# Sort operands with two tiles innermost instead of eight, and the last layer's gathered step spread over three pairs

## The diff under test

It has two parts. The operands of the sort, and the one-hots of the counts, are kept as pairs of tiles (`[.., 2]` innermost) with the pair's number outermost, where all eight tiles (or four) of a block or slot stood side by side. `iota_r` shrinks to two copies. The last layer's node one-hots are made for two groups at a time in the same way, for which the sorted sources are stored by block. In the last layer the one-hots of a gathered step are made by one comparison without the weight, ACT multiplies them by the weight, and the parts of a gathered step are placed at three successive pairs.

```diff
-        iota_r = sb("iota_r", [P, P, SORT_TILES], F16)
+        iota_r = sb("iota_r", [P, P, 2], F16)
...
+        def by_two(ap, n):
+            return ap.rearrange("p (a n j) -> p a n j", n=n, j=2)
...
-        at_slot = [sort_area(800 + 512 * k, 512).rearrange("p (r j) -> p r j", j=SORT_TILES) for k in range(2)]
+        at_slot = [by_two(sort_area(800 + 512 * k, 512), P) for k in range(2)]
...
-        fields = [ap.bitcast(F16).rearrange("p (f b j) -> p f b j", f=FIELDS, j=SORT_TILES)
+        fields = [ap.bitcast(F16).rearrange("p (f a b j) -> p f a b j", f=FIELDS, b=BLOCKS, j=2)
...
+            def numbers(first, n, times):
+
+                return iota_r[:, first:first + n, :].rearrange("p (o n) j -> p o n j", o=1).to_broadcast([P, times, n, 2])
...
-                V.tensor_tensor(at_block[u.slot], iota_r[:, 0:BLOCKS, :], unit_of(node_b, u).to_broadcast([P, BLOCKS, SORT_TILES]),
-                                ALU.is_equal).then_inc(s_blk, 1)
+                V.tensor_tensor(at_block[u.slot], numbers(0, BLOCKS, SORT_TILES // 2), unit_of(node_b, u, BLOCKS), ALU.is_equal)\
+                 .then_inc(s_blk, 1)
...
-                    V.tensor_copy(src_cell[:, cells], ps_fields[:, 0:BLOCKS])
+                    V.tensor_copy(src_cell.rearrange("p (b k) -> p b k", k=GROUPS)[:, :, bass.ds(u.group, 1)],
+                                  ps_fields[:, 0:BLOCKS].rearrange("p (b o) -> p b o", o=1))
...
                 for j in range(SORT_TILES):
-                    ins = T.matmul(ps_fields, at_slot[u.slot][:, :, j], fields[u.slot][:, :, :, j], start=False, stop=False,
+                    ins = T.matmul(ps_fields, at_slot[u.slot][:, j // 2, :, j % 2], fields[u.slot][:, :, j // 2, :, j % 2], start=False, stop=False,
...
-                    ins = T.matmul(to, one_p[g.slot][:, 0:P_NODE, j], one_b[g.slot][:, :, j],
+                    ins = T.matmul(to, one_p[g.slot][:, j // 2, 0:P_NODE, j % 2], one_b[g.slot][:, j // 2, :, j % 2],
...
                 def node_hots(b):
-                    V.tensor_tensor(node_hot[b % 2].rearrange("p (k n) -> p k n", n=P_NODE),
-                                    iota_w[:, 0:P_NODE].rearrange("p (o n) -> p o n", o=1).to_broadcast([P, GROUPS, P_NODE]),
-                                    src_slot[:, :, b, :].to_broadcast([P, GROUPS, P_NODE]), ALU.is_equal).then_inc(s_shot, 1)
+                    V.tensor_tensor(by_two(node_hot[b % 2], P_NODE), numbers(1, P_NODE, HALF),
+                                    by_two(src_slot[:, b, :], 1).to_broadcast([P, HALF, P_NODE, 2]), ALU.is_equal).then_inc(s_shot, 1)
...
+                def onehots(n):
+                    dve.wait_ge(s_tot, n + 1)
+                    dst_onehots(onehot[n % SLOTS][:, :], dst_rel, (CELL_STEPS + n) * TILES).then_inc(s_oh, 1)
...
                         n = Item(0, i + 1, SLOTS, SLOTS)
-                        window_onehots(n, CELL_STEPS)
                         same_sources(n, ps[0], CELL_STEPS)
...
+                            if i < 2:
+                                dst_hots(b + 1, i)
+                            if i == 2:
                                 dst_hots(b + 1, 2)
                                 dst_hots(b + 1, 3)
-                            if i == 3:
+                            if i == 4:
                                 node_hots(b + 1)
...
                     if t in TAIL3_AT:
                         turn(TAIL3_AT.index(t))
+                    if t - 2 in TAIL3_AT and TAIL3_AT.index(t - 2) + 2 < TAILS:
+                        onehots(TAIL3_AT.index(t - 2) + 2)
...
# ScalarE
+                def weigh_onehots(n):
+                    act.wait_ge(s_oh, 3 * G + n + 1)
+                    for j in range(TILES):
+                        tile = onehot[n % SLOTS][:, j * P:(j + 1) * P]
+                        e = (CELL_STEPS + n) * TILES + j
+                        ins = act.activation(tile, tile, ACT.Copy, scale=w_edge[:, e:e + 1])
+                    ins.then_inc(s_ohw, 1)
...
-                    if t in TAIL3_AT:
-                        turn(TAIL3_AT.index(t))
+                    if t in TAIL3_AT and TAIL3_AT.index(t) + 1 < TAILS:
+                        weigh_onehots(TAIL3_AT.index(t) + 1)
+                    if t - 1 in TAIL3_AT:
+                        copy_totals(Item(0, TAIL3_AT.index(t - 1), SLOTS, SLOTS), ps[2][:, 0:TILES * D])
+                    if t - 2 in TAIL3_AT and TAIL3_AT.index(t - 2) + 1 < TAILS:
+                        copy_from(TAIL3_AT.index(t - 2) + 1)
...
# TensorE
                     if t in TAIL3_AT:
-                        turn(TAIL3_AT.index(t))
+                        totals(TAIL3_AT.index(t))
+                    if t - 1 in TAIL3_AT:
+                        turn(TAIL3_AT.index(t - 1))
```

More of the change, by code:

```diff
@@ L264, in gnn_layers @@
         onehot = [sb(f"onehot{s}", [P, TILES * WINDOW]) for s in range(SLOTS)]
-        one_p = [sb(f"one_p{s}", [P, P, TILES], BF16) for s in range(SLOTS)]
-        one_b = [sb(f"one_b{s}", [P, BLOCKS, TILES], BF16) for s in range(SLOTS)]
+        one_p = [sb(f"one_p{s}", [P, TILES // 2, P, 2], BF16) for s in range(SLOTS)]
+        one_b = [sb(f"one_b{s}", [P, TILES // 2, BLOCKS, 2], BF16) for s in range(SLOTS)]
         wdst = sb("wdst", [P, TILES])
@@ L328, in sort_area @@
             return hT[:, SORT + o:SORT + o + n].bitcast(F16)
-        at_block = [sort_area(400 * k, 400).rearrange("p (b j) -> p b j", j=SORT_TILES) for k in range(2)]
-        at_slot = [sort_area(800 + 512 * k, 512).rearrange("p (r j) -> p r j", j=SORT_TILES) for k in range(2)]
-        in_four = sort_area(1824, 200).rearrange("p (b j) -> p b j", j=4)
-        in_two = [sort_area(2024 + 100 * k, 100).rearrange("p (b j) -> p b j", j=2) for k in range(2)]
+        def by_two(ap, n):
+            return ap.rearrange("p (a n j) -> p a n j", n=n, j=2)
+        at_block = [by_two(sort_area(400 * k, 400), BLOCKS) for k in range(2)]
+        at_slot = [by_two(sort_area(800 + 512 * k, 512), P) for k in range(2)]
+        in_four = by_two(sort_area(1824, 200), BLOCKS)
+        in_two = [by_two(sort_area(2024 + 100 * k, 100), BLOCKS) for k in range(2)]
         prior = sort_area(2224, 50)
-        half_sums = sort_area(2280, 200).rearrange("p (b j) -> p b j", j=SORT_TILES)
-        quarter_sums = sort_area(2480, 100).rearrange("p (b j) -> p b j", j=SORT_TILES)
+        half_sums = by_two(sort_area(2280, 200), BLOCKS // 2)
+        quarter_sums = by_two(sort_area(2480, 100), BLOCKS // 4)
         FIELD_COLS = FIELDS * BLOCKS * SORT_TILES // 2
-        fields = [ap.bitcast(F16).rearrange("p (f b j) -> p f b j", f=FIELDS, j=SORT_TILES)
+        fields = [ap.bitcast(F16).rearrange("p (f a b j) -> p f a b j", f=FIELDS, b=BLOCKS, j=2)
                   for ap in (hT[:, SORT + 2848:SORT + 2848 + FIELD_COLS], work[:, 0:FIELD_COLS])]
@@ L341, in gnn_layers @@
         w_kept = work[:, FIELD_COLS:FIELD_COLS + 3 * BLOCKS].bitcast(I32).rearrange("p (f b) -> p f b", f=3)
-        picked = sort_area(4848, 400).rearrange("p (b j) -> p b j", j=SORT_TILES)
+        picked = by_two(sort_area(4848, 400), BLOCKS)
         ranks = sort_area(5248, CELL_TILES // 2)
@@ L382, in gnn_layers @@
         dst_hot = [ap.bitcast(BF16) for ap in (aggT[:, O3:O3 + NCH * P // 2], work[:, 0:NCH * P // 2])]
-        src_slot = dst_slot.rearrange("p (k b o) -> p k b o", k=GROUPS, o=1)
+        src_slot = dst_slot.rearrange("p (b k) -> p b k", k=GROUPS)
         w_slot = dst_f[:, 0:CELL_COLS]
@@ L1264, in middle, with copy_from @@
                     act.activation(cell_term(q, 1), by_cell(row_sum[q % RING]), ACT.Copy).then_inc(s_mid, 1)
[L1266 to L1277, removed]
+                def weigh_onehots(n):
[5 more added lines that the diff above has]
+                    ins.then_inc(s_ohw, 1)
+                def copy_from(n):
+                    act.wait_ge(s_from, n + 1)
+                    act.wait_ge(s_tot, n + 1)
+                    act.activation(from_win[n % SLOTS], ps[1][:, :], ACT.Copy).then_inc(s_fromc, 1)
+                weigh_onehots(0)
+                copy_from(0)
+                for t in range(-2, LAYER_PAIRS + 3):
+                    if 0 <= t < LAYER_PAIRS:
                         middle(t)
@@ L1338, in _ @@
             link(V.tensor_copy(iota_f[:, :], iota_i[:, 0:WINDOW]))
-            V.tensor_copy(iota_r[:, :, :], spread(iota_i[:, 0:P], SORT_TILES))
+            V.tensor_copy(iota_r[:, :, :], spread(iota_i[:, 0:P], 2))
             V.tensor_scalar(iota_w[:, :], iota_i, 1.0, None, ALU.add)
@@ L1510, in make_terms, with unit_of @@
                 dve.wait_ge(s_lo, L * NC)
-            def unit_of(ap, u):
-                return ap[:, bass.ds(u.n * SORT_TILES, SORT_TILES)].rearrange("p (o j) -> p o j", o=1)
+            def unit_of(ap, u, n):
+                return by_two(ap[:, bass.ds(u.n * SORT_TILES, SORT_TILES)], 1).to_broadcast([P, SORT_TILES // 2, n, 2])
+            def numbers(first, n, times):
```

(64 more changed lines are left out.)

## The computation

```
edge_index = stack([src, dst])
h = relu(layernorm(x));  x = x + L0(h, edge_attr_64, src, dst)       # msg = (h@Wn)[src] * filter(edge_attr)
h = relu(layernorm(x));  x = x + L1(h, edge_index)                   # agg[dst] += h[src]; two products with batchnorm
h = relu(layernorm(x));  x = x + L2(h, src, dst)                     # norm of sqrt(deg[src]*deg[dst])
h = relu(layernorm(x));  x = x + L3(h, edge_index, edge_weight)

def L3(h, edges, w):
    dst, src = edges[0], edges[1]        # rows are fetched by src here, that is by the edge's dst, and summed by src
    msgs = bn_relu(h[src] @ W_prep + b_prep) * w[:, None]
    agg  = segment_sum(msgs, dst) / maximum(count(dst), 1)
    return bn_relu(concat([h, agg], 1) @ W_upd + b_upd)
```

## The kernel as it stood

| | before |
|---|---|
| median of 3 runs | 7550.92 us (7539.43 to 7557.44) |
| profiled execution, its own time | 7549.61 us |
| its span | 7547.7 us |
| PE busy | 5467.8 us (72%) |
| DVE busy | 4731.5 us (63%) |
| POOL busy | 4743.3 us (63%) |
| ACT busy | 3077.3 us (41%) |
| granted PE clock, mean | 0.763 of full speed |
| scatter of the last layer (POOL, x796) | 1617 ns each |
| unweighted one-hot of 512 elements (DVE, x789) | 681 ns each |

### One profiled run, no edit

How to read it: one execution, slowest core, us unless ns; L and a number is a source line. 1 busy time by engine, 2 the same in 40 slices (tenths; PEclk the granted TensorE clock), 3 DMA queues, 4 the chain that set the end, 5 groups by cost and what they waited for, 6 DMA issues and landing times.

```text
span 7547.7 us, 117063 instructions
## 1 busy us (share of the span) xinstructions
PE 5467.8 (72%) x29156; PEld 3743.5 (50%) x29174; DVE 4731.5 (63%) x14738; ACT 3077.3 (41%) x10168; POOL 4743.3 (63%) x3991
## 2 busy tenths in 40 slices
PE   3788888888887784777787567778856666666664
PEld 3444444444455653544432454444746666666663
DVE  7666666666666655444456544555557777777774
ACT  1333333333344435655554322222334444444442
POOL 3666666666677735777770577776046667767771
PEclk9877777777788866778896578898567777777775
DMA  1311111111112202222220322222123333333333
GB/s 45 115 40 39 40 40 40 40 39 40 40 45 48 47 20 63 63 63 61 59 56 25 80 65 64 63 61 49 29 42 41 40 38 44 42 41 42 43 42 105
DMA packets 415473, 376.94 MB, mean 50 GB/s; under 512 B 216187, under 2 KB 319879, under 8 KB 414701
## 3 DMA queue, kind: packets, MB, share of 16 engines
q0 software_dynamic: 215616, 129.75, 15.1%
q1 hardware_dynamic: 195408, 240.44, 9.9%
q10 hardware_dynamic: 3926, 0.89, 0.1%
HBM read 307.43 MB, written 63.33 MB: 49 GB/s over the span
## 4 chain that ended last, share of the span: by engine, by line
PE 40%; DVE 20%; DMA 15%; issue 11%; POOL 6%; ACT 5%; DVEq 1%; SPq 1%; POOLq 0%; ACTq 0%
DMA gath<-table,idx 13%; PE ps L2232 9%; PE ps L2196 8%; POOL gath L857 6%; PE ps L2471 5%; DVE aggT L1945 3%; DVE onehot L1935 3%; PE ps L2167 2%; PE ps L2182 2%; DVE stats_win L2006 2%; ACT aggT L1253 2%; PE ps L2270 2%; PE ps L2285 2%; PE ps L2288 1%; DVE cells_h L2016 1%
## 5 line engine op out<-in xcount | busy, mean ns | idle before, releaser
L857 POOL DMA_INDIRECT gath<-table,idx x3156 | 3362.1, 1065 | 1478.3 <-issue 1097.7
L917 POOL DMA_INDIRECT acc<-aggT,to_idx x796 | 1287.0, 1617 | 848.2 <-ACT aggT L1218 634.4
L2196 PE MATMUL ps<-onehot,gath 128*64 128x128 f32 x3184 | 546.5, 328 | 510.6 <-DMA gath<-table,idx 510.1
L2471 PE MATMUL ps<-aggT,onehot 128*128 128x128 f32 x1592 | 358.9, 397 | 577.8 <-DVE aggT L1945 577.8
L1740 DVE TENSOR_SCALAR work<-iota_w,hT 128x32 bf16<-128x32 f16 (+11 forms) x2400 | 578.4, 301 | 303.6 <-PE ps L2288 300.7
L2196 PEld LDWEIGHTS ps<-onehot,gath 128*64 128x64 f32 x3184 | 439.7, 166 | 570.4 <-DMA gath<-table,idx 567.5
L1075 ACT ACTIVATE hT<-ps 128x256 f32<-128x256 f32 x391 | 150.2, 384 | 1351.1 <-PE ps L2172 1351.1
L1153 ACT ACTIVATE cells_h<-ps 128x384 bf16<-128x384 f32 x1200 | 560.6, 481 | 286.7 <-PE ps L2270 284.6
L1728 DVE TENSOR_SCALAR hT<-hT,part_no 125x1280 bf16<-125x1280 f16 x240 | 136.9, 570 | 776.9 <-PE ps L2270 599.6
L2196 PE MATMUL ps<-onehot,hT 128*64 128x128 f32 x3128 | 512.3, 317 | 139.2 <-DVE hT L1633 104.5
L2471 PEld LDWEIGHTS ps<-aggT,onehot 128*128 128x128 f32 x1592 | 309.4, 289 | 600.4 <-issue 598.7
(11 more groups left out here) (326 smaller groups left out, 12166.3 us busy)
## 6 DMA issues: line engine op xcount, KB each, us to landing
hT<-cell_rows SPq DMA_DIRECT2D x240, 312.5 KB
gath<-table,idx POOLq DMA_INDIRECT x3156, 2.5
hT<-in_edge_attr SPq DMA_DIRECT2D x390, 128.0 KB
aggT<-cell_dst SPq DMA_DIRECT2D x100, 384.0 KB
acc<-zeros SPq DMA_DIRECT2D x104, 125.0 KB
acc<-aggT,to_idx POOLq DMA_INDIRECT x796, 3.2
table<-work SPq DMA_DIRECT2D x100, 125.0 KB
aggT<-acc SPq DMA_DIRECT2D x100, 125.0 KB
```

Source lines behind the costliest of these rows:

```text
L857: nc.gpsimd.indirect_dma_start(out=gath[g.slot][:, j * D:(j + 1) * D], out_offset=None, in_=table[L][:, :], in_offset=bass.IndirectOffsetO ...
L917: nc.gpsimd.indirect_dma_start(out=acc[j][:, :], out_offset=bass.IndirectOffsetOnAxis(ap=to_idx[g.slot][:, j:j + 1], axis=0), in_=total[g. ...
L2196: ins = T.matmul(to, rows[:, j * D:(j + 1) * D], onehot[slot][:, j * WINDOW:(j + 1) * WINDOW], start=(j == 0), stop=(j == TILES - 1))
L2471: ins = T.matmul(to[:, tile], onehot[n.slot][:, tile], same[n.slot][:, tile], start=True, stop=True)
```

## A guess before measuring

PE was taken to bound the sorting, then GpSimd's gathers; VectorE to lead the last layer. 230 us there plus 250 us here made 480 us less: 7,070 us, 8 in 10 between 6,920 and 7,210.

## Timing with the edit

New time over old: 0.902, so faster.

The kernel after takes 6814.2 us (median; 6794.41 to 6822.67) against 7554.2 us for the kernel before on the same chip, a ratio of 0.902 (0.8996 to 0.9044): 740 us less, where 480 us less, 7,070 us, was forecast. The profiled execution spans 6808.1 us.

What follows compares the result with a forecast made beforehand.

Steps and rivals of the forecast that it cites:

- both terms: First layer: 230 us less from the sorting steps; last layer: 250 us less; sum 480 us.
- its price for one matmul: First layer's sorting: a placing matmul of 500 columns, read 4 bytes apart, estimated at 0.4 us, from 1.06.
- Its way to a slower kernel: 4-byte columns cost PE like 16-byte ones, one-hots lose pace, ScalarE's 199 x 1.2 us delay pairs: 7,700 us; slower 0.03.
- 8.5 us for eight placing matmuls: First layer's sorting, before: eight matmuls at 1.06 us each take about 8.5 us of PE in three steps.
- the 5 us saved in three steps: First layer's sorting: PE's placing falls to 3.2 us for a unit of eight tiles, 5 us less in three steps.
- the pace of the sorting steps: First layer: 6.5 us a step now, about 5.75 expected, near 5.7 behind the sorting; 288 x 0.8 = 230 us.
- VectorE leads: Last layer: VectorE sets the pace, with four weighted one-hots and a burst of source comparisons per gathered step.
- 199 x 0.7 + 100 x 0.75 = 215 us: Last layer: work VectorE sheds, 0.7 us for each gathered step and 0.75 us for each block's node one-hots.
- 35 us for the spreading: Last layer: part of VectorE's 260 us wait for ScalarE won back over three pairs, less ScalarE's extra work; 35 us added.
- The prediction's term of 199 x 0.7 = 139 us: Last layer: one comparison of 0.68 us replaces four weighted one-hots of 0.347 us, 0.7 us less on VectorE per gathered step.
- the predicted rate: Last layer: node one-hots at the rate of the sort's comparisons, 0.95 us a block instead of 1.71.
- The ceiling: Last layer: GpSimd's four scatters at 1.6 us and their issue keep a step above 7.5 us, against 9.5 now.

## Review

### Why the prediction was wrong

The prediction was 480 us less, 7,070 us (6,920 to 7,210); the kernel after takes 6814.2 us against 7554.2 us, 740 us less. The direction held, both terms were too small (230 against 364 us in the first layer, 250 against 378 us in the last), and the time fell below the range.

**The main cause, first half: PE no longer reads the placed columns 16 bytes apart.** With that reading alone put back, DVE's writing left as it is (PE then places other values than it should, with the same operations), the kernel took 7160.2 us, 346 us more. The prediction named this, and its price for one matmul held: it put the matmul of 500 columns at 0.4 us instead of 1.06, and it measured 0.404. Its way to a slower kernel, that 4 bytes apart costs as much as 16, fell with it. That the moving columns pay and not PE's weights was seen with the fields alone stored 16 bytes apart again and the weights left in pairs: 1.06 us a matmul. The Trainium skill, Advanced Engine Details and Errata, Memory Cachelines, says that SBUF is read in lines of 16 bytes and that at least two hits on a line are needed for full speed. By that rule a column every 16 bytes has a line to itself and pays, and a column every 4 bytes does not; the trace agrees, 1063 against 404 ns, and a matmul of 512 columns that lie side by side takes PE 387 ns in the kernel before.

The prediction's 8.5 us for eight placing matmuls was too much, since it added up durations that overlap: eight in a row take 7.06 us in the chain of the kernel before. With 0.26 us of PE for one of them now, the 5 us saved in three steps come out all the same.

**The step that failed there was the pace of the sorting steps, 6.5 us before and 5.75 us after, summed as 0.8 us for each of 288 though the two differ by 0.75.** Both paces were mis-sized. The 6.5 us were counted from 1600 to 2200 us, past the end of the sorting at 2158 us; from 400 to 2150 us it is 6.73 us. The 5.7 us were 14 whole steps in 80 us of the stretch behind the sorting; from 2260 to 2640 us it is 272/4 steps, 5.59 us, and the sorting itself reached 5.44 us. The bound was named right (GpSimd issuing gathers), but not what it allows: four gathers at 1.053 us and 0.285 us of issue behind each are 5.35 us. The gathers of the kernel before, 1.115 us and 0.286 us, would give 5.60 us. In the stretch behind the sorting the same gathers take 1.111 us in the kernel after, as long as they took before (1.115 us in the sorting, 1.099 behind it). Why they are shorter in the sorting of the kernel after was not tried, and stays open. In sum 288 x (6.73 - 5.44) = 371 us, less 7 us that the steps behind the sorting lost, against 230.

**The main cause, second half: the gathered step of the last layer no longer runs as one burst inside one pair.** The prediction said that VectorE leads, and summed the work taken off it, 199 x 0.7 + 100 x 0.75 = 215 us, with 35 us for the spreading. This is the step that failed in kind: it is nearly the other way round. With the new schedule alone, all of VectorE's work put back, the kernel took 6850.2 us and the last layer's pairs 1518 us against 1860, 341 us less; the work taken off VectorE is worth the other 36 us. In the burst VectorE made one-hots and comparisons (2.1 us), PE multiplied them (about 2 us), ScalarE then had to copy before it made the next pair's terms, and VectorE waited for those. That wait was 262.7 us in 1500 us for VectorE, while ScalarE waited 615.2 us for PE's product and GpSimd waited 302.6 us for ScalarE. VectorE's busy share of 77% (1155.58 of 1500 us) was not the bound; the bound was a ring of engines in turn.

Two things are left open in this half. The granted clock of the pairs rose from 0.75 to 0.82, a term that the prediction did not have; beside the burst it was 0.80, and PE's product with the one-hots then took 1.60 instead of 1.80 us a step, 39 us over 199 steps, so a like part of the 341 us may be PE's quicker work and not the schedule. Between one burst (clock 0.80) and the spread schedule (0.84), both with VectorE's weighing and the new node one-hots, the difference is 250 us. And the new schedule also makes the block's own one-hots at other pairs; no run parts that from the spreading.

**ScalarE's weighing brings nothing here.** With the spreading kept and VectorE weighing again the kernel took 6811.3 us, as the kernel after. With one burst and ScalarE weighing it took 7041.5 us, with one burst and VectorE weighing 7061.4 us, 20 us gained, because the work stays in the same ring, now on ScalarE. The prediction's term of 199 x 0.7 = 139 us was also mis-sized as VectorE's work: its busy time fell by 0.42 us a step in the burst and by 70 us in 1200 us of the spread schedule, about 85 us in all, since the four weighted one-hots overlap (1.02 us for four in the chain, and not 1.39). The Trainium skill, Perfetto Trace Analysis, Optimizing Scalar/DVE Operations, says that offloading to ScalarE may make sense if VectorE is saturated. VectorE was busy 90% of the spread stage with the weighing (1078.65 of 1200 us) and 84% without (1008.85 us), and the runs show no difference in time, since GpSimd set the pace at either.

**The node one-hots** got the predicted rate: 0.95 us was estimated from the sort's comparisons, 0.931 measured, from 1.712. The Trainium skill, Advanced Engine Details and Errata, VectorE Performance Modes, asks for 16-bit data and a unit step in the innermost dimension for two elements per cycle; the old form repeated one slot number along 125 elements, the new one reads pairs, and the trace agrees. Beside the burst the pairs took 115 us less with them, 78 us of which are VectorE's own time; in the spread schedule they and ScalarE's weighing together were worth 36 us.

**The ceiling was in the prediction and not used.** It said that the scatters keep a gathered step above 7.5 us against 9.5, and its 250 us let the step fall by 1.26 us only. It measured 7.46 against 9.36 us: the stage went all the way down to it, and 199 x 1.9 is 378 us. The scatters of the kernel before give that pace by themselves: four at 1.621 us and 0.245 us of issue behind each are 7.46 us.

### What to carry to other kernels

When one engine's cost is taken away and its stage has another engine that issues all the time, take the new pace from that engine's own sum (operations of a step at their mean, plus issue behind each), over a window of many steps that ends inside the stage, and not from the work removed. Do not multiply the duration of one PE or VectorE operation by a count where they follow each other closely; take the busy time of the group, or the length of the run of them in the chain. Where three engines wait for each other once in every round, in a ring, the position of the work can cost more than its amount: first spread it over the rounds in between, and only then count busy time. For operands that PE reads, neighbouring columns 4 bytes apart cost about as much as columns side by side (404 ns for 500 against 387 ns for 512), and 16 bytes apart 2.6 times the duration; spacings between were not run. With tiles innermost, two side by side serve VectorE as well as eight.

### What the runs showed of the hardware

- The 500-column f16 matmul takes 1063 ns with columns 16 bytes apart and 404 ns at 4 bytes; 512 columns side by side take 387 ns. It took 1.06 us in three kernels, with the weights 16 bytes apart in one and 4 bytes apart in two. At 16 bytes all 768 of the kernel before took 1.04 to 1.09 us at a mean granted clock of 0.76 in the stretch; at 4 bytes they took from 0.38 to 0.62 us at 0.81.
- Back-to-back operations of PE and VectorE overlap in the trace: eight matmuls of 1.06 us take 7.06 us, four one-hots of 0.347 us take 1.02 us. GpSimd's gathers and scatters do not (1048.6 us for 996 of 1053 ns).
- VectorE did not lose its pace with only two contiguous elements innermost, 0.676 us for 1,024 f16 elements against 0.681 with eight. But writing such pairs 16 bytes apart, with the inputs unchanged, took a product of 800 elements from 0.565 to 0.88 us; the kernel with this and PE's wide reading took 93 us more than with PE's wide reading alone.
- The reduction over blocks, 200 f16 elements, fell from 498 to 345 ns when its elements came 4 bytes apart instead of 16.
- An indirect scatter of 128 rows takes GpSimd 1.56 to 1.62 us on the mean of a stage and a gather 1.05 to 1.15 us. The medians over the whole kernel hardly differ between the kernels, 1.54 us for a scatter and 0.94 to 0.95 us for a gather; what lengthens the others was not tried.
